# Inverse norm of q read by the exponentials of a windowed attention, in place of a product on GpSimd

**Profile.** How to read it: one execution, slowest core, us unless ns; L and a number is a source line. 1 busy time by engine, 2 the same in 40 slices (tenths; PEclk the granted TensorE clock), 3 DMA queues, 4 the chain that set the end, 5 groups by cost and what they waited for, 6 DMA issues and landing times.

```text
span 172.7 us, 4332 instructions; the slowest of 8 cores (171.9 to 172.9 us)
## 1 busy us (share of the span) xinstructions
PE 160.7 (93%) x1532; PEld 141.3 (82%) x1532; DVE 120.7 (70%) x408; ACT 111.5 (65%) x291; POOL 69.5 (40%) x76
## 2 busy tenths in 40 slices
PE   6999988798899999989989999999998899999993
PEld 6988888576668989978947779878977798999992
DVE  4623939789989647557999966465586747988273
ACT  2120266178999999906899999896248377725630
POOL 0300199318998993831399944240131010010000
PEclk9999999999999999999999999999999999999999
DMA  6899999305020010000014000400000000001000
GB/s 137 216 301 316 313 337 325 147 0 123 21 46 0 4 31 4 4 4 0 0 25 104 0 0 4 96 0 4 2 0 0 6 0 0 0 4 32 0 0 30
DMA packets 3814, 11.38 MB, mean 66 GB/s; under 512 B 465, under 2 KB 1746, under 8 KB 3410
## 3 DMA queue, kind: packets, MB, share of 16 engines
q1 hardware_dynamic: 3376, 10.79, 21.8%
q10 hardware_dynamic: 418, 0.33, 0.8%
HBM read 8.99 MB, written 0.26 MB: 54 GB/s over the span
## 4 chain that ended last, share of the span: by engine, by line
PE 59%; DVE 13%; DMA 10%; ACT 9%; issue 3%; POOL 2%; SPq 1%; DVEq 0%; ACTq 0%
DMA pack_attn<-in_attn 10%; PE ps L792 9%; PE ps L687 4%; PE ps L672 4%; PE ps L648 4%; PE ps L501 4%; PE ps L498 4%; PE ps L658 4%; PE ps L499 4%; PE ps L626 3%; PE ps L724 3%; ACT spectra L913 3%; PE ps L633 2%; PE ps L494 2%; PE ps L680 2%
## 5 line engine op out<-in xcount | busy, mean ns | idle before, releaser
L521 PE MATMUL ps<-still 128*128 128x256 f32 x144 | 24.7, 316 | 1.5 <-DVE qT L1007 1.5
L521 PEld LDWEIGHTS ps<-still 128*128 128x128 f32 x144 | 20.7, 212 | 1.6 <-DVE qT L1007 1.5
L1365 POOL TENSOR_TENSOR rs<-rs,neg_half 128x2 f32<-128x2 f32 x8 | 5.5, 694 | 35.2 <-DVE rs L1014 35.1
L991 ACT ACTIVATE pack_experts<-ps,pack_experts 128x256 f32<-128x256 f32 x32 | 12.6, 475 | 8.9 <-PE ps L501 6.7
L913 ACT ACTIVATE spectra<-ps,peak 128x128 f32<-128x128 f32 x64 | 18.2, 399 | 0.2
L792 PE MATMUL ps<-pack_experts 128*128 128x128 f32 x128 | 16.1, 276 | 0.0
L792 PEld LDWEIGHTS ps<-pack_experts 128*128 128x128 f32 x128 | 15.2, 192 | 0.7 <-issue 0.5
L1403 POOL TENSOR_TENSOR t<-t,ss 128x512 f32<-128x512 f32 x12 | 12.4, 1040 | 5.9 <-ACT ss L878 5.7
L1360 POOL TENSOR_TENSOR wqkv_lo<-pack_attn,wqkv_hi 128x512 fp32r<-128x512 f32 x6 | 7.6, 1275 | 15.1 <-ACT wqkv_hi L826 15.1
L1180 DVE TENSOR_REDUCE peak<-ps 128x4 f32<-128x512 f32 x16 | 10.6, 683 | 4.0 <-PE ps L648 4.0
L1146 DVE TENSOR_REDUCE ss<-sq 128x8 f32<-128x512 f32 x16 | 10.7, 677 | 0.7 <-ACT sq L863 0.6
(11 more groups left out here) (216 smaller groups left out, 472.1 us busy)
## 6 DMA issues: line engine op xcount, KB each, us to landing
pack_experts<-in_experts SPq DMA_DIRECT2D x1, 2120.0 KB, 26.8
vskew<-arena SPq DMA_DIRECT2D x14, 130.0 KB, 2.3
pack_attn<-in_attn SPq DMA_DIRECT2D x1, 1280.0 KB, 17.2
pack_ffn<-in_ffn SPq DMA_DIRECT2D x2, 601.0 KB, 19.4
pack_attn<-in_attn SPq DMA_DIRECT2D x1, 1152.0 KB, 19.8
pack_filters<-in_filters SPq DMA_DIRECT2D x1, 768.0 KB, 7.6
pack_dft<-in_dft SPq DMA_DIRECT2D x1, 704.0 KB, 9.8
pack_rope<-in_rope SPq DMA_DIRECT2D x1, 640.0 KB, 12.0
```

The costliest lines, as they stand in the source:

```text
L521: last = mm(o[:, 0:CP], still[:, 0:P], still[:, 0:CP], start=True, stop=True)
L991: activation(eh[ring("exA", key, 4)][:, c, :], bank(stage, key, "h")[:, c * CP:(c + 1) * CP], ACT.Relu, bias=w["e_b1"][:, e, c:c + 1]).the ...
```

**Starting point.**

| | before |
|---|---|
| time, median of 3 runs | 175.77 us |
| lowest of them | 175.1 us |
| profiled execution, time | 175.53 us |
| profiled execution, span of the slowest core | 172.9 us |
| spans of the eight cores | 171.9 to 172.9 us |
| mean granted TensorE clock of the cores | 0.998 to 1.000 |
| TensorE busy | 160.7 us (93%) |
| VectorE busy | 120.7 us (70%) |
| ScalarE busy | 111.5 us (65%) |
| GpSimd busy | 69.5 us (40%) |

**Computes.**

```python
def _layer(x, ...):                      # DEPTH = 2 of these, HEADS = 8, DIM_HEAD = 64, WINDOW = 64
    h = shift_token(x)
    q, k, v = split(h @ wqkv, 3)
    q = l2norm(q) * qs                   # t / clip(norm(t), 1e-12), for each head
    k = l2norm(k) * ksc
    q, k = rotary_xpos(q, k)
    o = local_attention(q, k, v)         # softmax(8 * q k^T + mask), over the own and the earlier window
    x = x + o @ wo
    h = layernorm(shift_token(x)) * lg + lb
    a, g = split(h @ w1 + b1, 2)
    return x + (a * gelu(g)) @ w2 + b2
```

**Change tried.** GpSimd no longer multiplies q by its inverse norm: `kr` is left for k alone, and the transpose of q waits for `rsum`. The scores of q are then larger by the norm of q. VectorE's negated row maximum is multiplied by the inverse norm, in a small product of four numbers for each row behind each of the 16 reductions, and the exponential takes the inverse norm as its scale (a tensor operand) and the scaled maximum as its bias. The mask is still added to the scores as before. The unit lists of all four engines are ordered anew, through the whole kernel, with the same number of filler units.

```diff
--- before.py
+++ after.py
@@ -133,6 +133,7 @@
 TILES = [(0, 0), (0, 1), (0, 2), (0, 3), (1, 0), (1, 1), (1, 2), (1, 3)]
 HALVES = [(l, t, half) for l, t in TILES for half in range(2)]
 QK_TILES = [(l, t, n) for l, t in TILES for n in (1, 0)]
+K_TILES = [(l, t, 1) for l, t in TILES]
 LAYER_PAIRS = [(0, 0), (0, 1), (1, 0), (1, 1)]
 NORMS = [(0, 0), (0, 1), (1, 0), (1, 1), (2, 0), (3, 0), (2, 1), (3, 1)]
 EACH_PAIR = [(p,) for p in range(PAIRS)]
@@ -143,7 +144,7 @@
     "warm": [(n,) for n in range(WARM)], "hyT": [()], "bf": [()], "hyV": [()], "sd": [()], "hyG": [(0,), (1,)], "spec": [(0,), (1,)],
     "cvA": [(0,), (1,)], "cvB": [(0,), (1,)], "cvC": [(0,), (1,)], "cvI": [(1,)], "rope0": [()], "hyO": [()], "xadd": EACH_PAIR,
     "masks": [()], "xT": LAYER_PAIRS, "qkv": [(l, t, n) for l, t in TILES for n in (1, 0, 2)], "sq": QK_TILES, "vc": TILES,
-    "ssq": QK_TILES, "rope": QK_TILES, "rsum": QK_TILES, "rn": QK_TILES, "kr": QK_TILES, "qkt": QK_TILES, "sim": TILES, "mx": HALVES, "ex": HALVES, "pt": HALVES,
+    "ssq": QK_TILES, "rope": QK_TILES, "rsum": QK_TILES, "rn": QK_TILES, "kr": K_TILES, "qkt": QK_TILES, "sim": TILES, "mx": HALVES, "ex": HALVES, "pt": HALVES,
     "av": TILES, "nrm": HALVES, "ot": TILES, "wo": TILES,
     "sh": LAYER_PAIRS, "fl": LAYER_PAIRS, "fT": LAYER_PAIRS, "w1": [(l, p, j) for l, p in LAYER_PAIRS for j in range(len(HJ))],
     "w2": LAYER_PAIRS, "add2": EACH_PAIR, "zT": [(0, 0), (1, 0), (0, 1), (1, 1)], "l1p": EACH_PAIR,
@@ -155,41 +156,41 @@
 
 PROGRAM = {
     "tensor": """
-        warm.0 warm.1 warm.2 warm.3 warm.4 warm.5 warm.6 warm.7 warm.0 warm.1 warm.2 hyT.34 warm.5 warm.6 warm.7 warm.0
-        hyV.12 spec.3 cvA.5 hyG.6 cvB.01 hyG.2 warm.3 warm.5 spec.0 warm.7 cvA.3 warm.5 cvB.40 warm.5 warm.3 warm.1
-        warm.4 warm.5 warm.3 warm.1 warm.4 warm.5 hyO.3 warm.0 warm.7 warm.1 warm.4 warm.5 warm.2 warm.6 warm.0 warm.7
-        warm.1 warm.4 warm.5 xT.2 warm.6 qkv.3 qkv.0 xT.7 qkv.1 qkv.4 qkv.5 qkv.6 qkv.2 qkv.3 qkv.1 qkt.7 warm.6 qkv.0
-        qkt.6 sim.74 qkv.5 qkv.6 qkt.1 qkt.2 pt.7 pt.3 sim.14 av.27 qkt.0 qkt.3 warm.2 pt.1 sim.20 pt.3 warm.5 warm.4
-        ot.7 av.51 qkt.4 wo.3 qkt.7 ot.5 sim.21 wo.4 pt.3 sh.6 pt.7 warm.5 pt.0 warm.4 warm.2 warm.5 pt.1 av.43 fT.2
-        av.57 ot.0 w1.1 w1.6 w1.4 ot.3 wo.2 wo.5 sh.0 w2.7 warm.1 xT.6 warm.3 warm.2 warm.5 warm.4 fT.1 qkv.7 qkv.3
-        w1.2 w1.5 w1.0 qkv.4 qkv.6 w2.1 qkv.7 xT.2 qkt.5 qkv.0 qkv.3 qkv.1 qkt.6 qkv.4 qkt.2 qkv.0 sim.75 qkt.3 qkv.6
-        sim.12 qkv.3 qkt.7 qkt.0 pt.5 pt.1 sim.76 pt.0 pt.2 av.51 av.02 ot.5 warm.1 pt.7 ot.0 wo.1 qkt.2 wo.5 qkt.0
-        sh.1 sim.34 pt.2 warm.5 warm.0 av.67 fT.5 pt.0 pt.2 ot.3 w1.1 w1.6 w1.4 av.75 warm.0 w2.2 ot.1 wo.6 wo.3 warm.4
-        warm.0 warm.7 zT.5 sh.2 l1p.16 sc.40 warm.3 fT.7 warm.5 warm.1 warm.6 warm.3 warm.2 warm.5 warm.1 warm.6 warm.3
-        warm.2 w1.0 w1.4 w1.5 zT.1 w2.6 exA.3 exA.2 exA.7 exA.0 gate.4 zT.5 exB.1 l1p.63 exA.2 sc.70 exB.5 gT.4 exA.6
-        gb.2 exB.4 exA.2 exB.3 exB.0 exA.7 exB.1 exB.6 zT.2 exB.5 gate.4 exA.3 exA.7 exA.0 exB.2 exA.1 exA.6 exA.5 gT.4
-        exB.3 exA.7 gb.0 exB.1 exB.6 exA.4 exB.5 exB.0 exB.2 exB.3
+        warm.0 warm.1 warm.2 warm.3 warm.4 warm.5 warm.6 warm.7 warm.0 hyT.12 warm.3 warm.4 warm.5 warm.6 warm.7 hyV.01
+        spec.3 cvA.4 hyG.5 cvB.70 hyG.1 warm.3 spec.4 warm.6 warm.7 cvA.3 cvB.27 warm.4 warm.3 warm.0 warm.2 warm.4
+        warm.3 warm.0 warm.2 warm.4 warm.3 hyO.0 warm.6 warm.7 warm.2 warm.4 warm.3 warm.1 warm.5 warm.6 xT.7 warm.2
+        warm.4 warm.3 warm.1 warm.5 qkv.0 warm.6 xT.2 qkv.4 qkv.3 qkv.1 qkv.5 warm.7 qkv.6 qkv.0 qkv.3 qkv.7 qkt.2
+        qkv.4 qkt.6 sim.71 qkt.2 qkv.6 qkt.5 sim.20 qkv.5 pt.7 pt.3 qkt.1 qkt.4 av.73 warm.1 sim.14 qkt.7 pt.2 pt.6
+        ot.0 qkt.3 av.72 wo.6 ot.0 sim.73 wo.2 warm.5 warm.6 warm.1 sh.0 pt.4 pt.5 pt.2 warm.6 warm.1 warm.7 pt.3 av.61
+        fT.4 av.75 ot.2 w1.0 w1.3 ot.6 w1.1 wo.4 wo.7 warm.5 sh.2 w2.0 warm.6 xT.3 warm.4 warm.5 fT.7 qkv.1 qkv.6 w1.0
+        w1.4 w1.5 qkv.2 qkv.3 w2.7 qkv.1 xT.0 qkv.4 qkt.5 qkt.6 qkv.7 qkv.3 qkv.2 qkv.0 qkt.4 sim.51 qkt.6 qkv.7 sim.34
+        pt.6 qkt.5 pt.1 qkt.6 av.01 sim.65 pt.7 warm.3 pt.0 ot.4 av.37 qkv.1 warm.0 ot.3 wo.7 qkt.4 wo.0 qkt.6 pt.3
+        sh.7 sim.02 pt.4 warm.6 warm.5 av.13 fT.6 pt.5 warm.4 pt.0 warm.7 w1.1 w1.2 w1.4 av.76 warm.5 w2.0 ot.1 ot.2
+        wo.4 wo.5 zT.3 sh.7 l1p.60 sc.12 warm.4 warm.5 warm.3 warm.6 warm.0 warm.4 fT.5 warm.3 warm.6 warm.0 warm.4
+        warm.1 warm.2 w1.7 w1.3 w1.6 zT.0 w2.4 exA.1 exA.2 gate.5 exA.7 exA.3 zT.6 exB.0 l1p.41 exA.2 sc.65 exA.4 exB.7
+        exB.3 gT.2 exB.1 exA.5 exA.6 gb.4 exB.2 exB.5 zT.6 exB.4 exB.0 exA.7 gate.6 exA.3 exA.1 exA.2 exA.7 exB.5 exA.6
+        gT.3 exB.1 gb.2 exB.4 exA.3 exB.7 exB.6 exA.2 exB.0 exB.5 exB.1
     """,
     "scalar": """
-        hyT sd spec cvB split masks split split spec split split cvB split split split split split split xT sq sq xT rn
-        vc sq vc sq rn rn qkt sq rn qkt sq vc rn sq ex ex qkt qkt pt pt rn sq ex qkt qkt ex rn pt pt rn ot ex qkt vc
-        qkt ot split ex ex ex pt pt pt pt split fT split ot w1 w1 ot w1 xT fT sq sq w1 w1 w1 rn sq rn sq xT vc vc rn
-        qkt sq sq rn qkt qkt rn rn sq qkt ex sq ex ex qkt qkt ex pt pt pt pt ex rn ot rn ot vc vc qkt split qkt ex pt
-        pt ex ex fT pt w1 pt w1 w1 ot ot zT l1p sc fT w1 w1 w1 zT exA exA exA exA zT l1p gate exA gT sc exA exA exA zT
-        exA exA exA gate exA exA gT exA exA exA
+        hyT sd spec cvB split split split spec masks split split split split cvB split split split xT split sq xT sq rn
+        vc sq rn sq rn sq vc vc qkt sq qkt sq rn rn qkt rn qkt ex ex sq pt pt qkt qkt rn ex ex qkt pt pt ot qkt rn vc
+        ex ot ex ex ex pt pt pt pt fT w1 ot split ot split w1 w1 split xT fT sq sq w1 w1 w1 rn sq rn xT vc sq rn vc sq
+        sq qkt qkt sq qkt rn rn qkt ex ex pt sq pt qkt qkt ex ex pt pt rn rn ot ex ot rn vc qkt qkt ex vc pt pt ex ex
+        fT pt w1 pt w1 w1 split ot ot zT l1p sc fT w1 w1 w1 zT exA exA zT l1p gate exA exA exA sc exA gT exA exA zT exA
+        exA gate exA exA gT exA exA exA exA
     """,
     "vector": """
-        lnA lnA lnB lnB bf sd cvB cvC cvI cvB cvC xadd lnA xadd lnB lnA xT lnB ssq rope xT ssq rope ssq rope ssq rope
-        ssq rope mx mx rope ssq rope mx ssq nrm mx rope ssq nrm mx mx nrm nrm wo mx wo mx sh fl nrm nrm fT nrm nrm w1
-        w1 wo wo w1 sh w2 fl xT fT rope w1 ssq w1 w1 ssq rope w2 rope ssq xT ssq rope rope ssq ssq rope mx mx rope mx
-        rope mx ssq ssq mx nrm nrm nrm nrm mx wo wo sh mx mx fl nrm nrm fT w1 w1 w1 nrm add2 nrm w2 lnA wo lnB wo zT sh
-        l1p fl sc av1 fT lnA w1 lnB w1 w1 add2 zT w2 lnA lnB zT gate sc gb l1p exB av1 exB lnA exB exB lnB exB zT exB
-        exB exB gate gb exB exB exB exB exB exB exB exB
+        lnA lnA lnB lnB bf sd cvB cvC cvI cvB cvC xadd lnA xadd lnB lnA xT lnB ssq rope ssq xT ssq rope rope ssq ssq
+        rope rope ssq mx mx rope rope ssq mx mx nrm rope nrm mx ssq nrm nrm wo mx mx wo mx sh fl nrm nrm fT nrm nrm w1
+        w1 wo wo w1 sh w2 fl xT fT rope w1 ssq w1 w1 ssq rope w2 rope ssq xT ssq rope ssq rope rope mx mx ssq mx rope
+        rope mx ssq nrm ssq nrm mx nrm nrm mx wo wo sh mx mx fl nrm add2 fT w1 w1 w1 nrm nrm nrm w2 lnA lnB wo wo zT sh
+        l1p sc fl av1 fT lnA add2 w1 lnB w1 w1 zT w2 lnA lnB zT gate sc l1p av1 lnA gb lnB exB exB zT exB exB exB exB
+        gate exB gb exB exB exB exB exB exB exB exB exB
     """,
     "gpsimd": """
-        lnA lnA split split split rope0 split split split lnA lnA rsum kr rsum kr rsum rsum kr kr rsum rsum kr kr split
-        rsum rsum kr kr split split split split split sh split split fl sh fl rsum kr rsum rsum kr kr rsum kr rsum rsum
-        kr kr rsum rsum kr kr sh fl split lnA sh fl lnA lnA lnA
+        lnA lnA rope0 split split split split lnA lnA split split split rsum kr rsum rsum kr rsum rsum kr split rsum
+        rsum kr rsum split split split sh fl split split split sh fl rsum kr rsum rsum kr rsum rsum kr rsum rsum kr
+        rsum sh fl split lnA sh fl lnA lnA lnA
     """,
 }
 
@@ -228,7 +229,7 @@
         "hT_lo": ("xT", 1), "hn_lo": ("fT", 1), "zT_lo": ("zT", 1), "ln_step": ("lnA", 3), "y_ready": ("lnB", 1),
         "bf_step": ("bf", 2), "bf_sb": ("bf", 2), "sd_diffs": ("sd", 1), "cv_m1": ("cvB", 1), "cv_m2": ("cvB", 1),
         "cvI_step": ("cvI", 2), "cv_in": ("cvI", 1), "cvC_step": ("cvC", 4), "cv_out": ("cvC", 1), "x1": ("xadd", 1),
-        "rot": ("rope", 2), "ss": ("ssq", 1), "nmax": ("mx", 1),
+        "rot": ("rope", 2), "ss": ("ssq", 1), "top": ("mx", 1), "nmax": ("mx", 1),
         "rden": ("nrm", 1), "o_sb": ("nrm", 1), "wo_y": ("wo", 1), "sh_step": ("sh", 3),
         "fl_sb": ("fl", 1), "glu": ("w1", 1), "ffn_y": ("w2", 1), "x2": ("add2", 1),
         "l1v_sb": ("l1p", 1), "sc_step": ("sc", 2 * TP), "nmax1": ("sc", 1), "den1": ("av1", 1), "rden1": ("av1", 2),
@@ -430,6 +431,10 @@
         def o_rows(l, t):
 
             return t1[ring("sim", (l, t), 4)][:, 0, :, :]
+
```

(15 more changed lines are left out.)

**Effect.** Run time went up by 4.3%.

| | before | after |
|---|---|---|
| time, all cores at a granted clock of 0.98 or more | 175.5 us | 182.9 us (182.76 and 183.01) |
| ratio to before, 95% interval | | 1.043 (1.0375 to 1.0485) |
| span, quickest and slowest core | 171.9 and 172.9 us | 177.9 and 180.8 us |
| ScalarE busy | 111.5 us | 116.8 us |
| VectorE busy | 120.7 us | 128.2 us |

The kernel is slower by 4.3%. Executions in which some cores ran at a granted clock of about 0.85 are left out of the ratios, and where a kernel had no others, its quickest core stands for it.

What follows compares the result with a forecast made beforehand. The prediction held that no single engine bounds each layer's attention, where the change acts. It summed 175.8 - 2.0 (GpSimd) + 2.2 (ScalarE and VectorE) - 0.8 (fewer fillers) = 175.2 us, range 171.8 to 178.4 us.

Steps and rivals of the forecast that it cites:

- 2.0 us gained from GpSimd: Attention of both layers: only the first product of q in each lies on the path; its removal gains 2.0 us.
- 0.8 us from fewer fillers: New unit orders put fewer fillers ahead of the last zT and w1 units: 0.8 us allowed as gain.
- 1.6 us lost on ScalarE: Of about 5 us added to 64 exponentials, 0.8 us lands on the path in layer 0 and 0.8 in layer 1.
- 0.6 us on VectorE: Of 4 us for 16 small products, 0.6 us lands on the path in layer 0, where VectorE is full.
- a second tensor operand at 0.08 us for each exponential: Softmax exponentials on ScalarE: reading a scale beside the bias costs 552 against 471 ns, 5 us in all.
- the overlap: ScalarE's added 5 us mostly stays off the path, in layer 1 since the chain runs mostly through TensorE.
- a wait of 0.99 us of TensorE for GpSimd: At 43.89 us TensorE waits 0.99 us for the layer's first product of q; the first scores follow.
- The rival named in the prediction: Attention: all exponentials' cost and half of VectorE's on the path, 7 us lost, 2.8 gained, 180.0 us; slower by over 2%: 0.16.

**Why the prediction missed.**

The forecast was 175.2 us, no change to speak of; the kernel took 182.9 us against 175.5. The sum was: 2.0 us gained from GpSimd, 0.8 us from fewer fillers, 1.6 us lost on ScalarE and 0.6 us on VectorE. Neither gain came, the loss on ScalarE was 2.4 to 2.6 us and that on VectorE 1.0 to 1.3 us, and two causes were not in the sum.

**The main cause is the arithmetic moved onto ScalarE and VectorE.** With the old unit orders and only the new arithmetic the kernel took 184 us (ratio 1.050). Taking away the scale operand there saved 3.6 us on the quickest core, taking away the small product 3.5 us. In the changed kernel the two are 2.6 and 1.3 us of the 6.0 us that the quickest core lost. The quickest core moves by some 0.5 us from one execution to the next; by medians over all executions the two are 2.4 and 1.0 of 6.3 us. The new orders as a whole are no cause beside the two parts of them named below: with the new arithmetic in place, the quickest core spans 177.9 us in the new orders and 179.5 us in the old ones.

**The scale operand: right price, wrong share of the path.** The prediction priced a second tensor operand at 0.08 us for each exponential from two other rows of activations. It was 0.09 us (eight in a row took 2.90 us with it and 2.18 without), 5.2 us in all. The Trainium skill, "ScalarE: Activation LUTs", section "What ACT_TABLE_LOAD costs", states about 93 ns for each such operand; the trace agrees. The failed step is the overlap: the prediction let only 0.8 us in each layer land on the path, 1.6 us in all, in layer 1 because the chain of waits ran mostly through TensorE. In the changed kernel it was 2.6 us. ScalarE was busy 26.86 of 28 us in layer 1's attention before. With it, it was busy 31.59 of 33 us, the chain of waits went from 9% to 31% ScalarE (on core 6 the exponentials alone from 2.5% to 11.5% of it), and TensorE, busy 98% of that stretch before, had idle time. That the chain ran mostly through TensorE did not mean that ScalarE had room.

**The small product: mis-sized, because its neighbour was left out.** The prediction gave each 0.25 us. Undisturbed it lasts 0.16 us, but five of 16 lasted 0.55 to 1.14 us: 5.8 us busy. The longest ended at 111.18 us and GpSimd's instruction beside it at 111.16 us. Both its inputs are in SBUF. The Trainium skill, "SBUF — State Buffer", section "Who interferes with whom", says that such a VectorE instruction contends with a GpSimd one that reads SBUF; the trace agrees. Without the product the quickest core gained 1.3 us in the new orders and 3.5 us in the old ones, where the products meet GpSimd more often (502 ns on average). The prediction had 0.6 us for it, on the path in layer 0 alone.

**Not seen: the reordered splits.** The new GpSimd list puts three weight splits ahead of layer 0's rotated sums, beside a layer norm on VectorE, and all that VectorE does in layer 0's attention stands behind that norm. Its two instructions took 2.43 us in place of 0.60 on every core. With the splits moved behind that stage the quickest core spanned 1.9 us less, and the ratio fell from 1.043 to 1.028. The Trainium skill, "SBUF — State Buffer", section "Who interferes with whom", names an instruction of a tensor and scalars too as one that can take the ports shared with GpSimd, when its operands meet conditions; the trace agrees, 2.43 against 0.60 us. The prediction read the lists for fillers only.

**Not seen: two fillers fewer at the start.** With 9 filler units ahead of the first transposes, not 11, one core could run its first products at 1.7 to 1.8 times their duration until about 14 us (ten fillers in 2.48 us and not 1.44, eight products of the projection in 2.08 and not 1.16) and end 3 us behind the quickest; the time is that of the slowest core. With all three other costs taken away the slowest core still spanned 175.7 us and the ratio was 1.015; with two filler units put back and nothing else, 172.9 us and 1.001. Fillers that long were on 11 of 48 cores in the profiled executions of the six kernels with 9 units, on four of them the projection too, and on none of 40 cores in the five with 11. The fillers were put back only in the kernel without the other costs, so for the changed kernel itself this part of the loss is carried over from there.

**The gains did not come.** The kernel without any of these costs, in which GpSimd still leaves out q, takes as long as before (1.001, 0.998 to 1.003); by medians over all executions its slowest core spans 172.8 us against 172.7, its quickest 172.1 against 171.5. So the 8.3 us taken from GpSimd and the new orders together gained nothing, and neither the 2.0 us nor the 0.8 us allowed for fewer fillers shows; no run took those later fillers alone. The 2.0 us were twice a wait of 0.99 us of TensorE for GpSimd ahead of the first scores. That wait was read in layer 0 only. In layer 1 of the kernel before, on the same core, TensorE's products wait for GpSimd once, for 0.18 us (its weight loads, which run beside the products, for 0.6 us at most):

```profile
87.40 0.66 PE L626 MATMUL ps<-pack_permute,pack_filters 128*128 128x128 f32 x4 [0.18 <-POOL pack_filters L1403]
```

So half of the gain had no such wait behind it. The other half did not arrive. In the kernel without the costs, on core 4, the first scores and what VectorE did up to the first maxima:

```profile
44.33 1.10 PE L657 MATMUL ps<-arena,qT 64*64 64x64 f32 x32 [0.52 <-ACT qT L910]
```

```profile
45.55 0.68 DVE L1024 TENSOR_TENSOR t<-ps,rope_c 128x512 f32<-128x512 f32 x1
46.15 0.67 DVE L1156 TENSOR_REDUCE ss<-sq 128x8 f32<-128x512 f32 x1
46.74 1.27 DVE L1190 TENSOR_REDUCE peak<-ps 128x4 f32<-128x512 f32 x2
```

and in the kernel before, on core 4:

```profile
44.68 1.10 PE L648 MATMUL ps<-arena,qT 64*64 64x64 f32 x32 [0.21 <-ACT qT L901]
```

```profile
46.22 1.28 DVE L1180 TENSOR_REDUCE peak<-ps 128x4 f32<-128x512 f32 x2
```

The first transposed input was copied at 32.87 us in the kernel without the costs, so the scores start 11.46 us behind it; before it was 11.73 us (44.68 against 32.95 us): TensorE now waits 0.52 us for ScalarE's copy of q. The first maxima start 13.87 us behind it, and 13.27 us before (46.22 against 32.95 us). VectorE has no gap ahead of them in either kernel. In the kernel before, the scores are ready at 45.78 us and VectorE takes them at 46.22; without the costs they are ready at 45.43 us and it takes them at 46.74, as its new list has six sums of squares ahead of the first maxima and the old one five. The wait was real, but what it held up next was already waiting for VectorE.

**The sum as measured.** Quickest core: 171.9 us, plus 2.6 for the scale operand, 1.3 for the product and 1.9 for the splits, is 177.7, against 177.9 measured; the scatter of some 0.5 us in each is larger than what is left. The slowest core is 2.9 us behind the quickest in place of 1.0, by the short lead of fillers in the kernel where it was tried. The rival named in the prediction, 180.0 us if all the exponentials and half of VectorE's cost were on the path, had the right side and the right engines, but came near by luck: it lost 5 us on the exponentials (measured 2.6) and 2 us on VectorE (1.0 to 1.3), gained 2.8 us that did not come, and had neither the splits nor the start. Slower by over 2% was given a chance of 0.16.

**What to carry to other kernels.**

Read the share of the engine that receives work in the stage where it receives it: above 90% there, take half or more of what is added as lost (here 2.6 of 5.2 us in the new orders, 3.6 of 5.8 us in the old ones), and take nothing as gained from one at 64 to 86% unless the next engine in line is idle when its result comes early. Price a VectorE instruction with SBUF inputs together with what GpSimd does at that time, and look, when lists are reordered, at what now stands beside the layer norms and other short steps that everything waits for. On many cores look at the slowest one too: two filler units at the start, four products, were worth 1.4% of the time.

**What the runs showed of the hardware.**

- A product of four numbers for each row, 0.16 us alone, lasts up to 1.14 us beside GpSimd; a norm of two instructions 2.43 us in place of 0.60, while GpSimd's two beside it took 2.50 us, 1.25 each.
- TensorE's first products can last 1.7 to 1.8 times as long on single cores (ten fillers in 2.48 us and not 1.44) while the granted clock of the stretch reads 1.00, with 18 filler products (3.7 to 4.2 us) ahead of the first transposes; with 22 (4.2 to 5.1 us) it was not seen on 40 cores. What decides on which core this happens stays open.
- A second tensor operand of an exponential costs 0.09 us also where eight of them run back to back.
